# Attention block with FFN: norms in two rounds per group, and the FFN's second matmul on f16 high and low parts

## The diff under test

- The inverse norms are computed in two rounds per group, `norms0` at slot 3 and `norms1` at slot 6 (VectorE), each for half of the pairs: for all groups but the first, pairs 0, 1, 6 and 7 in the first round, 2 to 5 in the second. A round has 64 instead of 128 packed columns. The sync engine's queue carries two sets of packing transfers, and loads pair 0 of the next group ahead of the second packing.
- Pair 0's units of the next group are issued at place 0 of slot 7 instead of place 4.
- `hid` gets a float16 high part and a float16 low part, made by VectorE from gelu's output (a cast and a subtraction for each of the four tiles, at the start of slot 7), and `y` is eight f16 matmuls in place of four f32 ones. `sgn2T` becomes f16.
- `squares` has six slots in place of eight.

```diff
@@ -56,15 +56,18 @@
     (0, 5): ["reciprocal1"],
     (1, 5): ["divide2"],
     (2, 1): ["divide3", "stats"],
-    (3, 5): ["apply"],
+    (3, 5): ["norms0", "apply"],
     (4, 5): ["reciprocal0"],
     (5, 1): ["ln2_apply"],
     (5, 5): ["divide0"],
     (6, 2): ["divide1"],
-    (6, 3): ["norms"],
+    (6, 3): ["norms1"],
+    (7, 0): ["hid0", "hid1"],
+    (7, 1): ["hid2"],
+    (7, 2): ["hid3"],
 }
 
-UNITS_AT = (0, 0, 0, 0, 0, 0, 0, 4)
+UNITS_AT = (0, 0, 0, 0, 0, 0, 0, 0)
 LN1_POWER_AT, LN2_POWER_AT = 3, 4
 BY_SCALAR = ("qk", "v", "h")
 
...
@@ -159,9 +160,9 @@
 
 
 RAW_SINGLE = 12
-NORM_ROWS = 2 * QKT
+NORM_ROWS = QKT
 PACKED = NORM_ROWS * TOK // P
-SUM_SEL, DEN_SEL = 32 + 6, 32 + 7
+SUM_SEL, DEN_SEL = 32 + 2, 32 + 7
 
 
 def raw_place(t, parity):
@@ -169,14 +170,15 @@
     return t if t < RAW_SINGLE else t + 4 * parity
 
 
-def norm_round(group, pair):
-
-    return 0 if isinstance(group, int) and group == 0 and pair < EARLY_PAIRS else group + 1
-
-
-def norm_row(t, e):
-
-    return NORM_ROWS // 4 * (t % 4) + 2 * (t // 4) + e
+def sum_place(i, group):
+
+    turn = (SS_FIRST if group == 0 else SS_ORDER).index(i)
+    return 2 * group + turn // 2, turn % 2
+
+
+def norm_row(t, place, e):
+
+    return NORM_ROWS // 4 * (t % 4) + 2 * place + e
 
 
 def build(nc, x, wq, wkv, wo, w1, w2, vectors, sel32, out):
...
@@ -340,34 +346,33 @@
             def load_residual(g):
                 sp.dma_start(residual[:, :, :].rearrange("p (s t) d -> p s t d", s=2), x_g[g]).then_inc(res_loaded, 16)
 
-            def pack_sums(r, parity, last_ss):
+            def pack_sums(r, last_ss):
 
                 taken(sp, last_ss)
                 rows = NORM_ROWS // 4
                 for c in range(4):
-                    sp.dma_start(sum_rows[parity, c * rows:(c + 1) * rows, :], sumsq[32 * c:32 * c + rows, :])\
+                    sp.dma_start(sum_rows[r % 2, c * rows:(c + 1) * rows, :], sumsq[32 * c:32 * c + rows, :])\
                         .then_inc(sums_out, 16)
                 sp.wait_ge(sums_out, r * 64 + 64)
-                sp.dma_start(packed[:, :], sum_rows[parity].rearrange("r (b q) -> (r b) q", q=PACKED))\
+                sp.dma_start(packed[:, :], sum_rows[r % 2].rearrange("r (b q) -> (r b) q", q=PACKED))\
                     .then_inc(sums_packed, 16)
 
-            def norms_to_dram(r, parity):
+            def norms_to_dram(r):
 
                 sp.wait_ge(rnorm_steps, r * NEWTON_STEPS + NEWTON_STEPS)
-                sp.dma_start(norm_rows[parity].rearrange("r (b q) -> (r b) q", q=PACKED), rnorm[:, :])\
+                sp.dma_start(norm_rows[r % 4].rearrange("r (b q) -> (r b) q", q=PACKED), rnorm[:, :])\
                     .then_inc(norms_out, 16)
 
-            def load_norms(g, j, parity):
-
-                r = norm_round(g, j)
-                if j == 0 or isinstance(g, int) and g == 0 and j == EARLY_PAIRS:
-                    sp.wait_ge(norms_out, r * 16 + 16)
-                if j and not (isinstance(g, int) and g == 0 and j < 2):
+            def load_norms(g, j):
+
+                r, place = sum_place(j // 2, g)
+                sp.wait_ge(norms_out, r * 16 + 16)
+                if g or j >= 2:
 
                     sp.wait_ge(units_ready, g * PAIRS + (j if j == PAIRS - 1 else j - 1))
                 for e in range(2):
-                    row = norm_row(2 * j, e)
-                    rows = norm_rows[0 if isinstance(r, int) and r == 0 else parity, row:row + NORM_ROWS // 4 + 1:NORM_ROWS // 4, :]
+                    row = norm_row(2 * j, place, e)
+                    rows = norm_rows[r % 4, row:row + NORM_ROWS // 4 + 1:NORM_ROWS // 4, :]
                     sp.dma_start(norms[j % 2][e * DH:(e + 1) * DH, :, :], rows.partition_broadcast(DH))\
                         .then_inc(norms_loaded[j % 2], 16)
 
...
@@ -411,26 +416,30 @@
 
                     taken(sp, job_of(g, "x", 0, prep, fin))
                     load_x(g + 2)
-                load_norms(g, 2, 1 - b)
-                load_norms(g, 3, 1 - b)
-                if isinstance(g, int) and g == 0:
-                    norms_to_dram(1, 1)
+                load_norms(g, 2)
+                load_norms(g, 3)
+                if g == 0:
+                    norms_to_dram(1)
                 if fin:
                     dens_to_dram(g - 1, 1 - b, 1)
                     load_dens(g - 1, 1 - b, 2)
                     load_dens(g - 1, 1 - b, 3)
-                load_norms(g, 4, 1 - b)
-                load_norms(g, 5, 1 - b)
-                load_norms(g, 6, 1 - b)
+                load_norms(g, 4)
+                load_norms(g, 5)
+                if prep:
+                    pack_sums(2 * g + 2, job_of(g, "ss", SS_ORDER[1], prep, fin))
+                load_norms(g, 6)
+                if prep:
+                    norms_to_dram(2 * g + 2)
                 dens_to_dram(g, b, 0)
                 load_dens(g, b, 0)
                 load_dens(g, b, 1)
-                load_norms(g, 7, 1 - b)
+                load_norms(g, 7)
                 if prep:
-                    pack_sums(g + 2, b, job_of(g, "ss", SS_ORDER[-1], prep, fin))
-                    norms_to_dram(g + 2, b)
-                    load_norms(g + 1, 0, b)
-                    load_norms(g + 1, 1, b)
+                    load_norms(g + 1, 0)
+                    pack_sums(2 * g + 3, job_of(g, "ss", SS_ORDER[3], prep, fin))
+                    load_norms(g + 1, 1)
+                    norms_to_dram(2 * g + 3)
                 if fin:
 
                     taken(sp, job_of(g, "ty", 0, prep, fin))
@@ -535,10 +544,11 @@
             def square(job, n, group):
                 if n >= SQUARES:
 
-                    act.wait_ge(work_full, first_or_later("ss", n // 4 - 2, group).number + 1)
+                    act.wait_ge(work_full, first_or_later("ss", (n - SQUARES) // 4, group).number + 1)
                 elif not (isinstance(group, int) and group == 0):
 
-                    act.wait_ge(work_full, first_or_later("ss", n // 4 + 2, group - 1).number + 1)
+                    last_there = n + (QKT - 1 - n) // SQUARES * SQUARES
+                    act.wait_ge(work_full, first_or_later("ss", last_there // 4, group - 1).number + 1)
                 return nc.scalar.activation(squares[:, n % SQUARES, :], work[:, job.bank, :], ACT.Square)
 
             def first_or_later(kind, turn, group):
@@ -565,9 +575,12 @@
                         copy = nc.scalar.activation(target, bank, ACT.Copy, scale=gq[:, i // 2:i // 2 + 1])
                 copy.then_inc(work_taken[job.bank], 1)
 
-            def gelu(job, i):
+            def gelu(n, job, i):
 
                 act.wait_ge(work_full, job.number + 1)
+                if n:
+
+                    act.wait_ge(hid_low, (n - 1) * HT + i + 1)
                 nc.scalar.activation(hid[:, i, :], work[:, job.bank, :], ACT.Gelu, bias=b1_sb[:, i:i + 1],
                                      scale=alpha1[:, i:i + 1]).then_inc(work_taken[job.bank], 1)
 
...
@@ -659,7 +672,7 @@
                     quad = (SS_FIRST if isinstance(group, int) and group == 0 else SS_ORDER).index(i)
                     pe.wait_ge(squares_ready, group * QKT + 4 * (quad + 1))
                     for c in range(4):
-                        mm = nc.tensor.matmul(bank[32 * c:32 * c + 32, :], sum_sel[i],
+                        mm = nc.tensor.matmul(bank[32 * c:32 * c + 32, :], sum_sel[quad % 2],
                                               squares[:, rank(4 * i + c, group) % SQUARES, :],
                                               start=True, stop=True)
                 elif kind == "pv":
@@ -691,9 +704,10 @@
                                               stop=(s == 1))
                 elif kind == "y":
                     for t in range(HT):
-                        taken(pe, find("h", t))
-                    for t in range(HT):
-                        mm = nc.tensor.matmul(bank, sgn2T[:, t, :], hid[:, t, :], start=(t == 0), stop=(t == HT - 1))
+                        pe.wait_ge(hid_low, group * HT + t + 1)
+                        for s, part in enumerate((hid_hi, hid_lo)):
+                            mm = nc.tensor.matmul(bank, sgn2T[:, t, :], part[:, t, :], start=(t == 0 and s == 0),
+                                                  stop=(t == HT - 1 and s == 1))
                 elif kind == "ty":
                     taken(pe, find("y", 0))
                     for t in range(NTT):
@@ -913,13 +927,11 @@
                     last = nc.vector.tensor_tensor(lo[:, :], bank, hi[:, :], ALU.subtract)
                 elif kind == "ss":
                     floor = (NORM_FLOOR * WSCALE) ** 2
-                    if i == 0 and not (isinstance(group, int) and group == 0):
-
-                        dve.wait_ge(sums_out, group * 64 + 64)
-                    if i == 3 and isinstance(group, int) and group == 0:
-
-                        dve.wait_ge(sums_out, 64)
-                    if i == 0:
+                    r, place = sum_place(i, group)
```

(43 more changed lines are left out.)

## The computation

```python
def _head_rmsnorm(x, gamma):
    norm = jnp.linalg.norm(x, axis=-1, keepdims=True)
    return x / jnp.maximum(norm, 1e-12) * ((gamma + 1.0) * 64 ** 0.5)[None, :, None, :]

def attn(tokens):
    x = _rmsnorm(tokens, norm_w)
    q = x @ Wq                                   # 16 heads of 64
    k, v = jnp.split(x @ Wkv, 2, axis=-1)
    q, k = _head_rmsnorm(q, q_gamma), _head_rmsnorm(k, k_gamma)
    sim = jnp.tanh(einsum('bhid,bhjd->bhij', q, k) / 50.0) * 50.0 * 64 ** -0.5
    return (softmax(sim, axis=-1) @ v) @ Wo

def ffn(x):                                      # 128 -> 512 -> 128
    h = gelu(x @ (alpha1 * sign(w1)).T + b1, approximate=False)
    return h @ (alpha2 * sign(w2)).T + b2

x = x + attn(_layernorm(x))
x = x + ffn(_layernorm(x))
```

## Where the time went without the edit

| | before |
|---|---|
| time, median of 3 (lowest to highest) | 1263.54 us (1258.88 to 1264.08) |
| profiled execution, its own time | 1265.63 us |
| its span | 1263.8 us |
| granted TensorE clock, mean | 0.972 |
| TensorE matmuls busy | 1166.2 us (92%) |
| VectorE busy | 670.0 us (53%) |
| ScalarE busy | 919.0 us (73%) |
| GpSimd busy | 440.6 us (35%) |
| DMA moved | 121.18 MB, mean 96 GB/s |
| chain that ended last: TensorE, DMA, VectorE | 61%, 17%, 13% |

### Profiler output for the unedited kernel

How to read it: one execution, slowest core, us unless ns; L and a number is a source line. 1 busy time by engine, 2 the same in 40 slices (tenths; PEclk the granted TensorE clock), 3 DMA queues, 4 the chain that set the end, 5 groups by cost and what they waited for, 6 DMA issues and landing times.

```text
span 1263.8 us, 20527 instructions
## 1 busy us (share of the span) xinstructions
PE 1166.2 (92%) x7560; PEld 572.4 (45%) x7560; DVE 670.0 (53%) x952; ACT 919.0 (73%) x1251; POOL 440.6 (35%) x551
## 2 busy tenths in 40 slices
PE   5796999999999998989999998999999999999775
PEld 1343444444444544444445444444544444454432
DVE  3455465654646464564755546474554647545532
ACT  6695788687777867768786876878687788767440
POOL 0243343324334332524324243432424343233410
PEclk9997999999999998999999999999999999999887
DMA  3424335251433524245262334526243452524330
GB/s 107 101 71 104 84 86 149 55 144 55 129 85 91 143 55 124 56 102 132 57 160 68 100 83 99 134 56 160 63 105 84 99 135 58 151 68 104 91 81 8
DMA packets 81984, 121.18 MB, mean 96 GB/s; under 512 B 8768, under 2 KB 39872, under 8 KB 81888
## 3 DMA queue, kind: packets, MB, share of 16 engines
q1 hardware_dynamic: 81072, 119.09, 37.1%
q10 hardware_dynamic: 816, 0.80, 0.2%
HBM read 112.90 MB, written 6.95 MB: 95 GB/s over the span
## 4 chain that ended last, share of the span: by engine, by line
PE 61%; DMA 17%; DVE 13%; SPq 5%; issue 2%; ACT 1%; POOL 0%; DVEq 0%; ACTq 0%; POOLq 0%
PE score L714 14%; PE work L671 12%; PE work L651 12%; DMA norms<-norm_rows 12%; PE work L632 8%; PE work L656 5%; PE den_ps L730 4%; PE work L662 3%; DVE units L893 3%; DMA norm_rows<-rnorm 2%; SPq L392 2%; DVE rden L876 2%; DVE o_sb L901 2%; DMA den_rows<-rden 2%; DVE rnorm L844 1%
## 5 line engine op out<-in xcount | busy, mean ns | idle before, releaser
L496 POOL TENSOR_TENSOR key_sums<-probs 128x512 f32<-128x512 f32 x256 | 358.5, 1422 | 604.6 <-ACT probs L599 603.4
L594 ACT ACTIVATE probs<-score 128x1024 f32<-128x1024 f32 x256 | 259.6, 1029 | 136.6 <-PE score L714 136.6
L714 PE MATMUL score<-units 64*128 64x256 f32 x2048 | 270.6, 406 | 32.4 <-DVE units L893 32.2
L599 ACT ACTIVATE probs<-probs 128x1024 f32<-128x1024 f32 x256 | 258.6, 1073 | 0.2
L542 ACT ACTIVATE squares<-work 128x512 f32<-128x512 f32 x256 | 155.1, 606 | 139.8 <-PE work L651 137.4
L671 PE MATMUL work<-probs,v_sb 128*64 128x256 f32 x2048 | 249.5, 386 | 0.5 <-ACT raw L563 0.5
L714 PEld LDWEIGHTS score<-units 64*128 64x128 f32 x2048 | 196.5, 195 | 110.4 <-issue 52.6
L893 DVE TENSOR_TENSOR units<-raw,norms 128x1024 f32<-128x1024 f32 x128 | 176.5, 1379 | 73.3 <-DMA norms<-norm_rows 72.6
L671 PEld LDWEIGHTS work<-probs,v_sb 128*64 128x64 f32 x2048 | 135.8, 137 | 115.5 <-issue 59.1
L927 DVE COPY o_sb<-work 128x512 f32<-128x512 f32 x128 | 88.2, 689 | 172.3 <-PE work L671 172.1
L632 PE MATMUL work<-o_sb,wo_sb 128*128 128x512 f32 x240 | 106.0, 594 | 0.0
(11 more groups left out here) (87 smaller groups left out, 1072.1 us busy)
## 6 DMA issues: line engine op xcount, KB each, us to landing
norms<-norm_rows SPq DMA_DIRECT2D x256, 256.0 KB, 5.1
dens<-den_rows SPq DMA_DIRECT2D x128, 256.0 KB, 4.6
x_in<-in_tokens_dram SPq DMA_DIRECT2D x16, 256.0 KB, 3.7
residual<-in_tokens_dram SPq DMA_DIRECT2D x16, 256.0 KB, 3.0
out_dram<-out_sb SPq DMA_DIRECT2D x16, 256.0 KB, 2.2
den_rows<-rden SPq DMA_DIRECT2D x128, 4.0 KB
sum_rows<-sumsq SPq DMA_DIRECT2D x68, 16.0 KB
packed<-sum_rows SPq DMA_DIRECT2D x17, 64.0 KB, 1.8
```

Source lines behind the costliest of these rows:

```text
L496: nc.gpsimd.tensor_tensor(key_sums[b][:, s, :, :], tiles[:, :, 0, :], tiles[:, :, 1, :], ALU.add)\
L594: nc.scalar.activation(probs[j % 2][s][:, :], score[:, s, :], ACT.Tanh, scale=1.0 / SOFTCLAMP).then_inc(scores_taken, 1)
L599: nc.scalar.activation(probs[j % 2][s][:, :], probs[j % 2][s][:, :], ACT.Exp, scale=SOFTCLAMP * DH ** -0.5).then_inc(probs_ready, 1)
L714: mm = nc.tensor.matmul(score[:, s, c:c + SEQ], keys, units[j % 2][own, 0, s * SEQ:(s + 1) * SEQ], start=True, stop=True)
```

## Expected

TensorE was taken to set the pace in groups of about 74 us; scores 2.0 us later, less part of 1.7 us from the clock, gave about 0.8 us lost in 15 groups, 12 us: 1276 us, range 1236 to 1302.

## Timing with the edit

The edit hardly moved the run time (+0.47%).

The changed kernel takes 1267.69 us (median; 1260.53 to 1272.67) against 1262.15 us before (1255.83 to 1266.91) in the same 20 rounds: ratio 1.0047, 95% interval 1.0031 to 1.0063. It is slower by about half a per cent. The profiled execution spans 1267.0 us.

A forecast was written before the change was run, and what follows sets the result against it.

The forecast's parts named there:

- What the change removes: the 2.2 us wait for pair 0's units, and 2.0 us of y: At each group's end on TensorE: 2.21 us wait gone, y from 3.70 to about 1.7 us; alone worth 4 us a group.
- The parts, four casts and subtractions, as an estimate 4.8 us: On VectorE before y: four tiles cast and subtracted, each operation up to 0.69 us, 4.8 us for all; y waits for the last.
- The packed load later by some 3 us behind pair 0's two loads: In the load queue: pair 0's two loads stand ahead of the sums, so packed lands some 3 us later, near 776.6.
- The first round pushing the reciprocal and all behind it by up to 1.3 us: On VectorE: the first round of norms, put ahead of the LN apply, delays the reciprocal and everything after by up to 1.3 us.
- The scores 2.0 us later: At the group's end on TensorE: the next group's first scores start near 788.2 against 786.16, 2.0 us later.
- The clock, of which 1.7 us might come back in the scores: In the next group's first scores: if the clock holds, 1.7 us come back; only part counted, since TensorE idles before y.
- The net of 0.8 us in each of 15 groups: Over the whole run: likeliest a net loss of about 0.8 us in each of 15 groups, 12 us; chance of slower 0.53.

## Afterwards

### Why the prediction was wrong

The kernel was forecast to become slower, 1276 us as the likeliest, and became slower by 5.5 us to 1267.69 us, inside the range of 1236 to 1302. The direction and the engine, VectorE, were right; the loss of 12 us was more than twice the measured one. Two terms of the sum failed. The forecast let part of 1.7 us come back in each group from a faster clock in the scores, and the clock fell more often instead: 10 of 13 groups had slow scores, against 4 before. And it put the run's start and end at nothing, which won 11 us. The loss of 0.8 us a group came out near the measured 1.1 us by luck, because the scores were also less late than forecast.

The main cause of the measured time, which the forecast had in its sum without pointing at it: pair 0's units were moved ahead of the high and low parts of the FFN's `hid` in VectorE's fixed order. With that one place put back and all else of the change kept, the kernel took 1221.21 us, 46 us less than the changed kernel. Times in a group are medians of the 13 groups that do all the work, counted from the start of slot 7's scores. The 1.2 us of units make the parts start at 5.2 instead of 4.0 us, which pushes the last subtraction into GpSimd's key sums (its additions for the softmax denominators), where it takes 1.64 instead of 0.69 us. y ends 2.1 us later (11.1 against 9.0). TensorE has waited before each of y's tiles by then, and in 10 of the 13 groups its granted clock drops behind these waits, in the group looked at to 0.50 and 0.61. Transposes and scores need another 1.5 us: from the end of y to the projection 5.5 against 4.1 us, 3.6 us in all. Against the 14.7 us before the change, that turns 1.6 us won in a median group (13.1) into 2.0 us lost (16.7). On the mean only 1.1 us are lost, because four groups before had slow scores as well.

Groups in which not all of this happens tell the three costs apart. With the packed sums put ahead of pair 0's loads, three groups had the parts at 4.95 us, an undisturbed subtraction and the full clock, and the projection at 13.9 us: 0.8 us more than 13.1 for the later start. In three groups of the changed kernel the parts started at 5.1 to 5.2 us, the subtraction was slow and the clock stayed full: 15.0 to 15.1 us, 1.1 to 1.2 us more, 0.95 of it the subtraction's. In the other ten the clock fell too: 16.3 to 17.7 us, with a median of 16.8, some 1.7 us more.

- **What the change removes: the 2.2 us wait for pair 0's units, and 2.0 us of y.** The wait was right: with the two rounds and an f32 y the kernel took 1229.06 us, and the wait for units fell from 32.2 to 4.9 us in all. Of y's 2.0 us little arrived: even with the units moved back y ended at 9.0 us, where the f32 y had ended at 9.4, because TensorE waits for the parts.
- **The parts, four casts and subtractions, as an estimate 4.8 us**: 4.3 us when nothing disturbed them, 5.3 us in the changed kernel. The estimate was close, but by luck: the wait behind GpSimd was not foreseen, and the casts took 0.43 us, not 0.69. That they cost by themselves was not claimed, and they do not: with the parts and one round of norms the kernel took 1252.66 us against 1264.08 before.
- **The packed load later by some 3 us behind pair 0's two loads**: the mechanism was right, the size too large. At the rate named, six loads in 6.64 us, two loads are 2.2 us. From the sums to the packed load the median rose from 5.0 to 6.9 us, and the round started 1.5 us later (-0.1 to 1.4). The 6.64 us were read from the group with the longest distance of the 13. It was not what set y, though. With the sums put ahead of those loads the distance was 5.0 us and the round started at -0.1 us again, the units then waited for their own norms, and the parts still started at 5.1 us; the kernel took 1253.75 us, with most of the gain in three groups where the parts just escaped the key sums.
- **The first round pushing the reciprocal and all behind it by up to 1.3 us**: it cost TensorE nothing. From the projection to the next slot 7 it needed 58.6 us before and after.
- **The scores 2.0 us later**: 1.4 us later, 14.01 against 12.65 us, and 1.0 us on the mean. The forecast read the start from a single group; its first scores came 12.96 us after slot 7's, later than the median.
- **The clock, of which 1.7 us might come back in the scores**: this step failed, and with the wrong sign. The group it was read from, with scores of 3.68 us, was one of 4 in 13; in the other 9 the scores before ran at the full clock and had nothing to give back. The change made low clocks the rule there, in 10 groups of 13, and from the scores to the projection the mean rose by 0.2 us.
- **The net of 0.8 us in each of 15 groups**: the 13 full groups lost 14.3 us, 1.1 us each. What the sum left out is that the run's start and end won 11 us. The start won 7.3 us before the first full group, where the wait for units had been longest (6.2 us); with the two rounds and an f32 y it won 7.5 us, with the parts and one round 0.8, so the rounds bring it. The end won 3.9 us behind the last full group: the last y took 3.5 us in place of 5.9, and from the last slot 7 on the changed kernel needed 48.7 us, those with an f32 y 54.0 and 54.3 us. Without that term 12 us stood where 3.2 us between the profiled spans and 5.5 us between the medians were measured.

What stays open: what decides whether the clock falls. Ahead of y's last three tiles TensorE waited 0.38, 0.46 and 1.40 or 1.41 us in the three groups that kept the full clock, and as long in most of those that lost it.

### What to carry to other kernels

An operation whose inputs come earlier than they used to need not be issued earlier: in an engine's fixed order each entry is paid by all that stand behind it, so look first at which of them another engine waits for. Before reading the price of a stretch from one group of a loop, read it from all of them; a median over 13 ends would have shown that the slow scores and the late packed load were the exception. And add up the first and last turns of the loop by themselves.

### What the runs showed of the hardware

A subtraction on VectorE with both inputs in SBUF took 0.69 us when it began 0.03 us ahead of GpSimd's additions, and 1.73 us when it began 0.09 us behind them. With that at the end of a chain, a shift of a tenth of a microsecond moved the next group's first projection by over 1 us: 13.9 us against 15.0 us or more. TensorE's granted clock was 0.50 in a stretch of 3.9 us in which the engine was busy all the time, behind four waits of 0.4 to 1.4 us. It fell so in 10 of 13 groups; in three, with the same waits, it stayed at 1.00, and with waits of 0.46 us at most at the same place it stayed at 1.00 in all 13.
